# Late units' chain dealt into other tiles, half the down weights centered on ScalarE, and a last norm that takes no mean

### What does this kernel compute?

```python
# 8 sequences x 128 steps x 256 channels, float32
x = layernorm(x + attn(x))          # time mixing, projections, a recurrence over the steps, output projection
x = layernorm(x + xattn(x, ctx))    # a second recurrence, with ctx as the values
probs = softmax(x @ router_w.T); rw, sel = top_k(probs, 8); rw = rw / sum(rw)
for e in range(32):                 # every expert sees every token
    h = silu(x @ w_gate[e]) * (x @ w_up[e])               # 96 inner
    acc = acc + h @ w_down[e] * w_e[:, None]
x = layernorm(x + acc)              # (v - mean(v)) / sqrt(var(v) + 1e-5)
```

### What was edited?

- The steps that give `fall` go from VectorE (`set_fall`) to GpSimd, which multiplies a ramp of step numbers.
- In the first tile the products with x2l come last and wait for it there.
- `center_y` of units 2 and 3 stands behind the down product in tiles 14 and 15, not ahead of it; `norm2` of both units stands late in tile 16, not early in 17; the router's matmuls, its exponential and its VectorE part all stand one tile earlier (18, 18, 18 and 19). `turn_gates(1)` stays in tile 21.
- In the second half ScalarE takes the row mean off the down weights before it splits them. x2, as upper part and rest, goes into the sums through an identity weight (4 matmuls); 6 matmuls with a zero weight are gone.
- For half 1 the residual, the mean and the centering are gone: the square and the norm read PSUM. Half 0 keeps them.

```diff
                 pool.wait_ge(s["ew"], next(done))
+                pool.wait_ge(s["ramp"], 2)
+                for c in range(CH):
+                    nc.gpsimd.tensor_scalar(fall[:, c, :], ramp[:, :], xwp[:, c:c + 1], 0.0, ALU.mult,
+                                            ALU.add).then_inc(s["fall"], 1)
                 nc.gpsimd.tensor_scalar(ew_s[:, :], vec[:, XW, :], 0.0, -100.0, ALU.min,
...
             def upper_w(w, i, raws):
                 act.wait_ge(s_raw[i % 2], 16 * raws)
                 need(act, s["down"], w - SLOTS + 1)
+                if not isinstance(w, int) or w >= TILES:
+                    mean, down_ = minus_mean[:, i % 2:i % 2 + 1], raw[i % 2][:, 2 * DIM:]
+                    nc.scalar.activation(junk, down_, ACT.Copy, scale=-1.0 / DIM,
+                                         accum_out=mean).then_inc(s["row_mean"], 1)
+                    act.wait_ge(s["row_mean"], w - TILES + 1)
+                    nc.scalar.activation(down_, down_, ACT.Identity, bias=mean).then_inc(s["wd_cen"], 1)
+                    act.wait_ge(s["wd_cen"], w - TILES + 1)
                 nc.scalar.activation(whi[i % SLOTS][:, :], raw[i % 2][:, :], ACT.Copy).then_inc(s["w_hi"], 1)
...
                 if n == 17:
                     upper_x2(2)
                     upper_x2(3)
-                if n == 19:
+                if n == 18:
                     exp_ln()
                     router_exp(1)
...
                 at = slice(*parts3[k])
-                act.wait_ge(s["cen3"], k + 1)
-                nc.scalar.activation(sq3[:, :, at], z3[:, :, at], ACT.Square).then_inc(s["sq3"], 1)
+                if k == 0:
+                    act.wait_ge(s["cen3"], 1)
+                    src = z3[:, :, at]
+                else:
+                    act.wait_ge(s["down"], STEPS_ALL)
+                    src = ps[:, 2:4, at.start - HT:at.stop - HT]
+                nc.scalar.activation(sq3[:, :, at], src, ACT.Square).then_inc(s["sq3"], 1)
...
-            def set_fall():
-                dve.wait_ge(s["pads"], 5)
-                dve.wait_ge(s["ew"], 1)
-                for c in range(CH):
-                    nc.vector.tensor_scalar(drop[:, :], ones[:, :], xwp[:, c:c + 1], None,
-                                            ALU.mult).then_inc(s["fall"], 1)
-                    dve.wait_ge(s["fall"], 2 * c + 1)
-                    nc.vector.tensor_tensor_scan(fall[:, c, :], ones[:, :], drop[:, :], 0.0, ALU.mult,
-                                                 ALU.add).then_inc(s["fall"], 1)
-                    dve.wait_ge(s["fall"], 2 * c + 2)
...
-                if n == 17:
-                    norm2(2)
-                    norm2(3)
                 if n == 18:
+                    router_a(1)
                     rest_x2(2)
                 if n == 19:
-                    router_a(1)
+                    router_b(1)
+                if n == 20:
                     rest_x2(3)
-                if n == 20:
-                    router_b(1)
...
+                if n == 16:
+                    norm2(2)
+                    norm2(3)
...
-            def residual3(k):
-                at, w = slice(*parts3[k]), parts3[k][1] - parts3[k][0]
-                a, hf = parts3[k][0] % HT, parts3[k][0] // HT
-                dve.wait_ge(s["sums"], hf + 1)
-                nc.vector.tensor_tensor(z3[:, :, at], ps[:, 2 * hf:2 * hf + 2, a:a + w], x2[:, :, at],
+            def residual3():
+                dve.wait_ge(s["down"], TILES)
+                nc.vector.tensor_tensor(z3[:, :, 0:HT], ps[:, 0:2, :], x2[:, :, 0:HT],
                                         ALU.add).then_inc(s["z3"], 1)
 
-            def center3(k):
-                at, w = slice(*parts3[k]), parts3[k][1] - parts3[k][0]
-                dve.wait_ge(s["mean3"], k + 1)
-                nc.vector.tensor_tensor(z3[:, :, at], z3[:, :, at],
-                                        ps[:, mean3_bank[k], 0:w].unsqueeze(1).to_broadcast([P, CH, w]),
+            def center3():
+                dve.wait_ge(s["mean3"], 1)
+                nc.vector.tensor_tensor(z3[:, :, 0:HT], z3[:, :, 0:HT],
+                                        ps[:, 0, :].unsqueeze(1).to_broadcast([P, CH, HT]),
                                         ALU.subtract).then_inc(s["cen3"], 1)
...
+                src = z3[:, :, at] if k == 0 else ps[:, 2:4, at.start - HT:at.stop - HT]
+                nc.vector.scalar_tensor_tensor(z3[:, :, at], src, -0.5,
...
-            for f in (residual3, center3, norm3):
-                for k in (1, 2):
-                    f(k)
+            for k in (1, 2):
+                norm3(k)
...
-                parts = [(k, whi, x_) for k in range(CH) for x_ in (x2h, x2l)]
-                parts += [(k, wlo, x2h) for k in range(CH)]
+                if isinstance(n, int) and n == 0:
+                    parts = [(k, w__, x2h) for w__ in (whi, wlo) for k in range(CH)]
+                    parts += [(k, whi, x2l) for k in range(CH)]
+                else:
+                    parts = [(k, whi, x_) for k in range(CH) for x_ in (x2h, x2l)]
+                    parts += [(k, wlo, x2h) for k in range(CH)]
                 for m, (k, part, x_) in enumerate(parts):
                     a = which * DIM + k * P
+                    if isinstance(n, int) and n == 0 and x_ is x2l:
+                        pe.wait_ge(s["x2l"], 2)
                     if part is wlo and which == 0:
                         pe.wait_ge(s["w_lo"], n + 1)
...
-            def down(n, j, hf, last_one=False):
+            def down(n, j, hf, start=False, stop=False):
                 i, w_ = j % 2, j % SLOTS
                 pe.wait_ge(s["hh"], n + 1)
                 pe.wait_ge(s["hl"], n + 1)
+                pe.wait_ge(s["w_lo"], n + 1)
                 for mo in range(CH):
                     a = 2 * DIM + mo * P
                     for w__, h_ in ((whi, hh), (whi, hl), (wlo, hh)):
                         last = mm(ps[:, 2 * hf + mo, :], w__[w_][:, a:a + P], h_[i][:, :],
-                                  start=False, stop=last_one and w__ is wlo)
-                last.then_inc(s["sums" if last_one else "down"], 1)
-
-            def sums(hf, **flag):
+                                  start=start and w__ is whi and h_ is hh, stop=stop and w__ is wlo)
+                last.then_inc(s["down"], 1)
+
+            def begin_with_x2():
                 for mo in range(CH):
-                    last = mm(ps[:, 2 * hf + mo, :], zero[:, :], x2h[:, 0, hf * HT:(hf + 1) * HT], **flag)
-                return last
+                    for x_ in (x2h, x2l):
+                        mm(ps[:, 2 + mo, :], same[:, :], x_[:, mo, HT:TOK], start=(x_ is x2h), stop=False)
...
-                down(n - 2, j - 2, hf)
+                down(n - 2, j - 2, hf, start=isinstance(n, int) and n == 2)
+                if between and n in (14, 15):
+                    center_y(n - 12)
                 up(1, n, j, hf)
...
-                if n == 14:
-                    center_y(2)
                 if n == 15:
                     variance(1, 2)
-                    center_y(3)
                 if n == 16:
                     variance(1, 3)
-                if n == 19:
+                if n == 18:
                     route(1)
                 if n == 21:
                     turn_gates(1)
...
-            pe.wait_ge(s["x2l"], 2)
...
+            pe.wait_ge(s["same"], 1)
+            begin_with_x2()
             for j in range(2):
                 up(0, TILES + j, j, 1)
-                down(TILES - 2 + j, TILES - 2 + j, 0)
+                down(TILES - 2 + j, TILES - 2 + j, 0, stop=(j == 1))
...
-            down(STEPS_ALL - 1, STEPS_ALL - 1, 1, last_one=True)
-            for f in (mean3, variance3):
-                for k in (1, 2):
-                    f(k)
+            down(STEPS_ALL - 1, STEPS_ALL - 1, 1, stop=True)
+            for k in (1, 2):
+                variance3(k)
```

More of the change, by code:

```diff
@@ L60, in build @@
         cbo = sb("cbo", [P, CH])
-        zero = sb("zero", [P, P], f32r)
+        same = sb("same", [P, P], f32r)
+        junk = wp[:, V_, 0, :]
+        minus_mean = sb("minus_mean", [P, 2])
         eps = sb("eps", [P, 1])
@@ L69, in build @@
         ones = sb("ones", [P, STEPS])
-        drop = sb("drop", [P, STEPS])
+        ramp = sb("ramp", [P, STEPS])
         fall = sb("fall", [P, CH, STEPS])
@@ L146, in build @@
         parts3 = [(0, HT), (HT, HT + UT), (HT + UT, TOK)]
-        mean3_bank, var3_bank = [0, 4, 5], [1, 6, 7]
+        var3_bank = [1, 6, 7]
         s_x = [sem(f"x_in{i}") for i in range(2)]
@@ L152, in build @@
         s_wp = [sem(f"wp{i}_in") for i in range(2)]
-        names = """consts pads zeros cen ew fall keepw wo_ps wo dx rmixed silu_r kvmixed k_proj v_proj r_proj
+        names = """consts pads small same cen ew ramp fall keepw wo_ps wo dx rmixed silu_r kvmixed k_proj v_proj r_proj
             kept_k kept_v kept_r relu_k e2 e1 e1z e2v num1 den1 rden1 wkv y1 o_proj kept_z x1 xs
@@ L156, in build @@
```

(37 more changed lines are left out.)

### What did one profiled run look like?

The page is one execution under the profiler, slowest core; times in us unless marked ns, Lnnn a source line. Parts: engine busy times, 40 slices in busy tenths (PEclk is TensorE's granted clock), DMA queues, the critical chain, the costliest instruction groups (busy, mean ns, idle before and its releaser), DMA issues.

```text
span 327.3 us, 3884 instructions
## 1 busy us (share of the span) xinstructions
PE 288.4 (88%) x1214; PEld 228.2 (70%) x1214; DVE 213.5 (65%) x339; ACT 174.0 (53%) x286; POOL 119.9 (37%) x103
## 2 busy tenths in 40 slices
PE   2898788989999898878998949999999999999971
PEld 2777566768888675656886638887778788888841
DVE  5999989799824739799529674456536644444443
ACT  1685665463547593843494715444557544444233
POOL 6833240221323565445223424354333544444200
PEclk9999797979999999999999969999999999999997
DMA  6801000104522213131221314733121433333001
GB/s 181 313 0 50 2 1 0 46 2 166 140 91 65 80 48 98 48 96 49 58 89 48 96 51 136 272 96 98 51 93 48 147 97 96 96 92 116 0 3 64
DMA packets 12833, 27.20 MB, mean 83 GB/s; under 512 B 1488, under 2 KB 4176, under 8 KB 12688
## 3 DMA queue, kind: packets, MB, share of 16 engines
q1 hardware_dynamic: 12288, 26.74, 26.0%
q10 hardware_dynamic: 528, 0.24, 0.3%
HBM read 25.80 MB, written 1.18 MB: 82 GB/s over the span
## 4 chain that ended last, share of the span: by engine, by line
PE 57%; DVE 24%; ACT 12%; issue 4%; DMA 1%; POOL 0%; DVEq 0%; ACTq 0%; POOLq 0%; SPq 0%
PE ps L1195 29%; PE ps L1206 15%; PE ps L1110 5%; ACT L472 2%; DVE ps L851 2%; DVE sg L845 2%; PE ps L1146 2%; PE ps L1310 2%; DVE slot L708 2%; ACT hh L477 2%; ACT L480 2%; DVE slot L680 2%; DMA x<-in_xT 1%; DVE slot L756 1%; PE ps L1060 1%
## 5 line engine op out<-in xcount | busy, mean ns | idle before, releaser
L271 POOL TENSOR_TENSOR wlo<-raw,whi 128x768 fp32r<-128x768 f32 x48 | 92.9, 1934 | 163.1 <-ACT whi L468 143.0
L1195 PE MATMUL ps<-x2h,whi 128*128 128x512 f32 x192 | 77.9, 406 | 1.5 <-DVE x2l L737 1.5
L1195 PE MATMUL ps<-x2l,whi 128*128 128x512 f32 x192 | 76.7, 400 | 0.0
L851 DVE TENSOR_TENSOR ps<-ps,sg 128x512 f32<-128x512 f32 x48 | 33.4, 695 | 49.7 <-PE ps L1195 49.5
L477 ACT ACTIVATE hh<-ps 128x512 fp32r<-128x512 f32 x48 | 28.7, 597 | 69.2 <-DVE ps L851 69.2
L1195 PE MATMUL ps<-x2h,wlo 128*128 128x512 f32 x192 | 60.9, 399 | 1.2 <-POOL wlo L271 1.2
L468 ACT ACTIVATE whi<-raw 128x768 fp32r<-128x768 f32 x48 | 40.4, 841 | 32.9 <-PE ps L1206 31.0
L857 DVE TENSOR_TENSOR hl<-ps,hh 128x512 fp32r<-128x512 f32 x48 | 33.0, 688 | 35.0 <-ACT hh L477 34.7
L1206 PE MATMUL ps<-hh,whi 128*128 128x512 f32 x96 | 40.4, 421 | 5.0 <-DVE hl L857 4.9
L1195 PEld LDWEIGHTS ps<-x2h,whi 128*128 128x128 f32 x192 | 36.7, 191 | 10.9 <-issue 2.4
L1195 PEld LDWEIGHTS ps<-x2h,wlo 128*128 128x128 f32 x192 | 36.2, 189 | 10.7 <-POOL wlo L271 2.1
(11 more groups left out here) (150 smaller groups left out, 361.2 us busy)
## 6 DMA issues: line engine op xcount, KB each, us to landing
raw<-in_experts SPq DMA_DIRECT2D x48, 384.0 KB, 3.1
gates<-gate_rows SPq DMA_DIRECT2D x14, 256.0 KB, 4.7
x<-in_xT SPq DMA_DIRECT2D x4, 256.0 KB, 6.0
ctx<-in_ctxT SPq DMA_DIRECT2D x1, 1024.0 KB, 9.7
wp<-in_wproj SPq DMA_DIRECT2D x1, 768.0 KB, 7.5
out<-dx SPq DMA_DIRECT2D x1, 512.0 KB, 4.0
out<-dx SPq DMA_DIRECT2D x2, 256.0 KB, 2.5
wp<-in_wproj SPq DMA_DIRECT2D x1, 256.0 KB, 6.0
```

Source lines behind the costliest of these rows:

```text
L271: nc.gpsimd.tensor_tensor(wlo[i % SLOTS][:, :], raw[i % 2][:, :], whi[i % SLOTS][:, :].bitcast(f32), ALU.subtract).then_inc(s["w_lo"], 1)
L851: nc.vector.tensor_tensor(ps[:, 5 + 2 * i, :], ps[:, 5 + 2 * i, :], sg[i][:, :], ALU.mult).then_inc(s["h"], 1)
L1195: last = mm(ps[:, 4 + 2 * i + which, :], part[w_][:, a:a + P], x_[:, k, hf * HT:(hf + 1) * HT], start=(m == 0), stop=(m == len(parts) - 1))
```

### How fast was the old version?

| | us |
|---|---|
| median of 3 executions (lowest to highest) | 328.14 (327.59 to 329.48) |
| the profiled execution, its span | 329.08, 327.3 |
| TensorE matmuls busy | 288.4 (88%) |
| VectorE, ScalarE, GpSimd busy | 213.5 (65%), 174.0 (53%), 119.9 (37%) |
| TensorE busy in 140 to 160, 160 to 180, 180 to 200 us | 16.88, 18.53, 14.31 of 20 |
| granted clock in the same stretches | 1.00, 1.00, 0.83 |
| TensorE busy in 220 to 300 us | 80.00 of 80, granted clock 1.00 |
| six down matmuls after the wait that ends at 193.06 us, elsewhere | 2.56, 1.39 |

### Did it help?

The kernel now needs 2.8% less time.

The changed kernel takes 318.19 us (median of 6 executions, 317.51 to 321.52), the kernel before 328.15 us (6 executions beside it, 327.59 to 329.48). The ratio is 0.9715, with a 95% interval of 0.9666 to 0.9764.

What follows compares the result with a forecast made beforehand. Bounds: TensorE in the second half, VectorE and ScalarE's chain stopping it at times in the first, small-step chains at both ends. Gains 1.6 + 0.5 + 7.5 + 0.5 + 2.7 = 12.8 us give 315.3 us, range 311 to 320.

Steps and rivals of the forecast that it cites:

- the second half: Tiles where TensorE is never idle, 4.19 us each: six zero-weight matmuls become four, about 0.5 us gained.
- the front: Start of the kernel: set_fall leaving VectorE gains 1.6 us, x2l products last in the first tile 0.5 us.
- the middle: TensorE's waits for centering, router and gate transposes plus slower matmuls, together 9.9 us; 7.5 us taken as gain.
- all gained: Front: the 1.6 us from set_fall's start to the difference after it, all gained if the second x load has landed.
- late x2l products: First tile: putting the x2l products last hides at most four matmuls, say 0.5 us.
- a pass fits: Second half: ScalarE idles 1.30 us before each hidden copy; even two 0.60 us passes of 512 columns would fit.
- The strongest way to the other side: Row sum and read-out outlast ScalarE's gap; 24 second-half tiles go to 4.8 us, 15 us lost, 330 us; slower: 0.02.
- The tail: End of the kernel: residual, mean and centering go, the square directly follows the last down product; 2.7 us gained.

Runs made afterwards that it cites:

- second profile: Profiled execution (317.82 us) from a second run of the changed kernel, no edit against it; that run's median was 318.77 us.
- first profile: Profiled execution of the changed kernel's first run against the kernel before, the longest of six at 321.52 us; that run's median was 318.19 us.

### Why was the prediction right, and which of its terms were not?

The forecast was 315.3 us with a range of 311 to 320; the kernel takes 318.19 us. The direction, the range and the place of the main gain were right. The sum promised 12.8 us and 10.0 came, since the terms of the front and of the second half were too large, by more than that of the middle was too small. That the total came so near is in part luck, since errors of both signs met in it: the middle gave 9.6 us and not 7.5, the front 1.4 us or, with a low clock, a loss of 3.1 us, and the second half a loss of 1.0 to 1.7 us.

**The main cause: the second router a tile earlier.** Before the change TensorE had stood still for 5.7 us in tile 21, waiting for VectorE to finish the second half's routing, and ran at a low clock afterwards. The change moves the second norm, the router's matmuls and its VectorE part forward and leaves the transposes that need them where they were. With the norm and the router put back alone, and all else left changed, the kernel took 325.61 us against 318.77 us of the changed one on the same chip. The stretch from tile 0's down product to that of tile 21 grew from 110.2 to 118.7 us. So this move is worth 6.8 of the 10.0 us in the medians, and 8.5 us in the profiles.

**The middle's size was put too low.** The forecast took 7.5 us out of 9.9 us, three waits of TensorE (for the centering, the router and the transposes) and about 1.4 us of slow matmuls (by their starts, 193.75 to 196.46 us, the six down matmuls behind the last wait took 2.7 us, not 2.56, against 1.39 elsewhere), holding back 2.4 us for a wait of tile 19's down product behind the routing. The stretch fell by 9.6 us, from 119.8 to 110.2 us, in both profiles taken of the changed kernel. The routing now ends at 186.65 us, and TensorE reaches the transposes only at 187.57 us; 0.55 us of idle time is left before that down product. Of the 9.6 us, undoing the router's move gives back 8.5, and undoing the order of centering and down product 1.0. With the centering alone put back ahead of the down product the kernel took 319.35 us. The forecast had 1.4 us for this. The order did away with two waits for the centering, 2.0 us in all, but brought 0.8 us of waiting for ScalarE's square and 0.3 us ahead of a down product.

**The front: "all gained" was the step that failed.** The forecast took 1.6 us for the `fall` computation leaving VectorE, on condition that the second x load had landed. It had not: the difference behind it now waits 1.36 us for that load and begins at 11.97 us, in the second profile at 11.71 us, where it had begun at 11.78 us. That term is nil there. The first tile's late x2l products (those with the rest of x2), put at 0.5 us, gave nothing that shows: with the old order the kernel took 317.33 us against 318.77 us. The first router's transposes began 7.4 us after VectorE wrote their input with either order. TensorE mostly just reached the first router's transposes earlier and waited there, 2.07 us, for VectorE. In the second profile, with the clock up, the front is still 1.4 us shorter than before. 0.5 us of it is two zero-weight matmuls ahead of tile 2. The rest lies before the first router's transposes, which began at 70.78 us instead of 71.66 us. About half of that is VectorE, which finished the first routing at 70.63 us instead of 71.10 us; the other half is that the transposes now begin 0.15 us behind it, and before the change 0.56 us, since TensorE came late, with matmuls at the lower clock behind its wait for x2l (granted clock 0.73 from 65 to 70 us). Which part of the change put VectorE ahead was not tried apart.

**The clock at the front is a term that the forecast did not have.** In the changed kernel's first profile the granted clock fell to 0.50 (1.2 GHz) between 75 and 80 us, after that wait for the transposes. In the second profile the wait was 2.08 us and the clock stayed at 1.00; the front was 4.5 us shorter. The profiled execution with the low clock took 321.52 us, that with the high one 317.82 us. The Trainium skill, in "TensorE: Matmul & The Clock Gate", Part 1, says that the hardware judges activity in windows that run freely and are not reset when a kernel starts, so one program changes clock at different points from run to run. The two profiles of one program agree with that; no run here shows the windows themselves.

**The second half: "a pass fits" was right for an ordinary tile and wrong for one.** The forecast counted 0.5 us of gain and no loss. In an ordinary tile the centering takes 1.09 us of ScalarE's gap of 1.30 us, and a tile still takes TensorE 4.18 us. Near tile 31 ScalarE also loads two tables for the norm of half 0 and back; with the centering on top, the weights came 1.1 us later and two tiles took 9.5 us instead of 8.4. With only the two passes left out they took 8.4 us again and the kernel took 316.24 us. The six zero-weight matmuls became four that do work, so two are saved, as forecast, ahead of tile 2; from tile 21 to the last down matmul the changed kernel is 1.0 to 1.7 us longer than before, not shorter. The strongest way to the other side, 0.6 us lost in each of 24 tiles, did not happen.

**The tail was nearly right.** 2.7 us were promised and 2.2 came: the time from the last down matmul to the end fell from 11.9 to 9.7 us. VectorE's last instruction does come 2.7 us sooner, 5.7 us after the last down matmul and not 8.4. From its end to the end of the span it is 3.4 us, where it was 2.9 us. Three of the other kernels with the new norm need 3.7 to 3.8 us there, and the one with the old norm put back 2.9 us again; the cause stays open. The gain was not for free either. With the last norm put back as before (and no zero-weight matmuls) the kernel took 317.83 us, no slower than with the new one: the tail is 2.2 us longer and the second half 2.1 to 2.7 us shorter. Against the kernel before, the new norm gains; against simply leaving out the zero weights, it gains nothing that these runs can show.

### What carries over to other kernels?

When an engine in program order waits once for a long chain on another, leave the consumer where it is and move the whole chain a step earlier; here the gain was the wait and the slow clock that followed it. Before counting time taken off a busy engine as gained, look for the load that lands just after it; before moving work to an engine with a gap in each round, look at the one round in which that engine also has something rare to do. And compare a shorter tail with what its preparation costs in the rounds before.

### What did the runs show of the hardware?

- A wait of TensorE of 2.1 us was followed by a granted clock of 0.50 from 75 to 80 us in one profile of the changed kernel, and of 1.00 in the other. The low clock cost 4.5 us at the front, more than the wait itself. Of six profiles of the changed kernel and its variants with this same wait, two show the low clock.
- A row sum by ScalarE's accumulator comes as two instructions, the pass (0.42 us for 256 columns) and a read of the accumulator (0.18 us). The pass that uses the sum as its bias takes 0.51 us.
- A table load took 1.28 us, and the next activation began 1.30 us after the load had begun (234.08 and 235.38 us). The Trainium skill, "ScalarE: Activation LUTs", section "What ACT_TABLE_LOAD costs", gives 1283 ns for the load, which the trace agrees with, and 1380 ns of draining beside it, which does not show here: by the trace a switch costs 1.3 us.
